# A two-layer expert kernel: the part of each expert layer ahead of its jobs is rebuilt

**Trace summary.** The page is one execution under the profiler, slowest core; times in us unless marked ns, Lnnn a source line. Parts: engine busy times, 40 slices in busy tenths (PEclk is TensorE's granted clock), DMA queues, the critical chain, the costliest instruction groups (busy, mean ns, idle before and its releaser), DMA issues. The chain is left out here.

```text
span 1315.6 us, 22615 instructions
## 1 busy us (share of the span) xinstructions
PE 1141.6 (87%) x7201; PEld 1034.1 (79%) x7201; DVE 906.1 (69%) x1847; ACT 675.6 (51%) x1124; POOL 455.3 (35%) x466
## 2 busy tenths in 40 slices
PE   4899799999997199999999999788998999999930
PEld 4888789998896178888888888687987988889930
DVE  5799756666663467977887786677995566666617
ACT  2454356666663155465556555344434666666610
POOL 3200336777754310211111111121004377777520
PEclk9599999999999589999999999856998999999975
DMA  7100236666662300100000000030003456666529
GB/s 228 64 1 17 68 100 207 196 203 190 191 187 88 133 33 33 33 0 32 32 6 26 1 1 1 14 116 33 0 17 96 155 191 198 200 190 194 174 70 351
DMA packets 88136, 133.91 MB, mean 102 GB/s; under 512 B 9060, under 2 KB 57096, under 8 KB 88072
## 3 DMA queue, kind: packets, MB, share of 16 engines
q1 hardware_dynamic: 68256, 87.84, 20.5%
q0 software_dynamic: 14976, 40.91, 9.8%
q10 hardware_dynamic: 4840, 4.36, 1.0%
HBM read 100.05 MB, written 33.03 MB: 101 GB/s over the span
## 5 line engine op out<-in xcount | busy, mean ns | idle before, releaser
L371 POOL DMA_INDIRECT ffn_rows_in<-xn_rows,slot_tokens x156 | 175.9, 1128 | 255.3 <-issue 247.1
L873 PE MATMUL ffn_out_ps<-ffn_w_hi,ffn_h_hi 128*128 128x256 f32 x880 | 254.1, 289 | 7.8 <-DVE ffn_w_lo L243 7.7
L873 PE MATMUL ffn_out_ps<-ffn_w_lo,ffn_h_hi 128*128 128x256 f32 x880 | 250.2, 284 | 0.0
L873 PE MATMUL ffn_out_ps<-ffn_w_hi,ffn_h_lo 128*128 128x256 f32 x880 | 250.0, 284 | 0.0
L379 POOL DMA_INDIRECT slot_y<-ffn_rows_out,slot_outs x156 | 166.9, 1070 | 155.4 <-DVE ffn_rows_out L596 116.9
L491 ACT ACTIVATE ffn_h_hi<-ffn_h 128x512 fp32r<-128x512 f32 (+1 forms) x248 | 139.5, 585 | 126.7 <-PE ffn_out_ps L873 126.6
L565 DVE TENSOR_TENSOR ffn_h_lo<-ffn_h,ffn_h_hi 128x512 fp32r<-128x512 f32 (+1 forms) x248 | 148.2, 627 | 73.9 <-ACT ffn_h_hi L491 72.3
L873 PEld LDWEIGHTS ffn_out_ps<-ffn_w_hi,ffn_h_hi 128*128 128x128 f32 x880 | 169.9, 193 | 11.0 <-DVE ffn_w_lo L243 8.7
L873 PEld LDWEIGHTS ffn_out_ps<-ffn_w_lo,ffn_h_hi 128*128 128x128 f32 x880 | 170.2, 193 | 0.6
L873 PEld LDWEIGHTS ffn_out_ps<-ffn_w_hi,ffn_h_lo 128*128 128x128 f32 x880 | 169.9, 193 | 0.0
L482 ACT ACTIVATE ffn_h<-ffn_hid_ps,job_b 128x512 f32<-128x512 f32 (+1 forms) x184 | 112.0, 621 | 84.8 <-PE ffn_hid_ps L860 72.5
(11 more groups left out here) (283 smaller groups left out, 2660.5 us busy)
## 6 DMA issues: line engine op xcount, KB each, us to landing
ffn_w_in<-in_rw SPq DMA_DIRECT2D x92, 512.0 KB, 3.6
xn_rows<-ffn_early SPq DMA_DIRECT2D x16, 512.0 KB, 2.9
attn_expert_out<-slot_y SPq DMA_DIRECT2D x8, 1024.0 KB, 5.5
ffn_combine_got<-slot_y SPq DMA_DIRECT2D x8, 1024.0 KB, 9.4
ffn_b_in<-in_rb SPq DMA_DIRECT2D x46, 128.0 KB, 3.9
x<-in_x SPq DMA_DIRECT2D x4, 1024.0 KB, 7.3
out_x<-x ACTq DMA_DIRECT2D x8, 512.0 KB, 9.0
ffn_rows_in<-xn_rows,slot_tokens POOLq DMA_INDIRECT x156, 3.4
```

Source lines behind the costliest of these rows:

```text
L371: pool.indirect_dma_start(rows_in[j.at][:, t, :], None, dram["xn_rows"], bass.IndirectOffsetOnAxis(ap=k.slot_tokens[:, j.cols + t:j.cols + ...
L873: last = pe.matmul(out_ps[:, t // 2, (t % 2) * D:(t % 2 + 1) * D], h[:, c, t * P:(t + 1) * P], w2[:, c, :], start=(c == 0 and n == 0 and t ...
```

**Old kernel.**

| what | value |
|---|---|
| median of 3 runs | 1316.62 us (1316.52 to 1321.37) |
| the profiled execution: its own time | 1317.4 us |
| the profiled execution: span | 1315.6 us |
| TensorE busy in the span | 1141.6 us (87%) |
| VectorE busy | 906.1 us (69%) |
| ScalarE busy | 675.6 us (51%) |
| GpSimd busy | 455.3 us (35%) |
| mean granted TensorE clock | 0.917 of full speed |

**Reference program.**

```python
x = x + 0.5 * ffn(layernorm(x), ...)     # x: 8 x 512 rows of 256, that is T = 4096 tokens
x = x + attention(layernorm(x), ...)
x = x + 0.5 * ffn(layernorm(x), ...)

def ffn(hidden, router_w, router_b, sw1, sb1, sw2, sb2, rw1, rb1, rw2, rb2):   # D = 256, H = 512, E = 8
    flat = hidden.reshape(T, d)
    router_probs = softmax(flat @ router_w + router_b)
    topk_probs, topk_idx = top_k(router_probs, 2)
    weights = zeros_like(router_probs).at[arange(T)[:, None], topk_idx].add(topk_probs)
    shared_out = gelu(flat @ sw1 + sb1) @ sw2 + sb2
    h1 = gelu(einsum('td,edh->teh', flat, rw1) + rb1[None])
    expert_out = einsum('teh,ehd->ted', h1, rw2) + rb2[None]
    return shared_out + einsum('ted,te->td', expert_out, weights)
```

**Modification.**

- The turns of the groups alternate between two pairs of PSUM banks (the pair used for jobs and the pair of the second product's output). The float32 copy in SBUF between turn and split is gone: ScalarE writes the high part straight from PSUM, and VectorE the low part.
- The scaling of the layer norm moves from VectorE to ScalarE, with a shift made by GpSimd. Loops over groups are unrolled.
- The router's weights are split once into high and low parts. Logits come from two float32r products per tile and half of the features, 16 and 8 columns wide, in place of one float32 product. They lie in a PSUM bank of their own; the hidden products get 3 banks in place of 4.
- All turns and logits are issued ahead of the first shared group. The best two experts are found by maximum, tie and index, in place of pairwise comparisons.
- Ranks over all tokens are summed in PSUM by 33 bfloat16 products, in place of two float32 products and a prefix sum on VectorE.
- VectorE names chunk n of the slots ahead of the shared work of group n+2; the slot lists are finished after group 5, and the table of experts after them. The addition of the shared bias moves behind the shared groups, into the jobs.

The core of the diff:

```diff
-        HB = 4
+        HB = 3
...
+        route_ps = ctx.enter_context(nc.psum_tensor(f"{name}_route_ps", [P, 512], F32))
...
+            return (turn_ps, out_ps)[g % 2]
...
+            return hid_ps[:, (KH * at + c) % HB, 0:width]
...
+                    last = act.activation(xn[p][:, t, :], k.x[:, GT * g + t, :], ACT.Identity, scale=rstd[:, p, t:t + 1],
+                                          bias=shift[:, p, t:t + 1])
...
+                act.activation(k.xT_hi[:, :, g * GN:(g + 1) * GN], turn_bufs(g)[:, :, :], ACT.Copy).then_inc(hi_done, 1)
...
+            for g in range(G):
+                if g < G - 1:
+                    scale(g + 1)
+                x_high(g)
+                if g == G - 3:
+                    w.w1_high(act, 0)
...
-                dve.tensor_tensor(k.xT_lo[:, :, at], xT32[p][:, :, :], k.xT_hi[:, :, at].bitcast(F32),
+                dve.tensor_tensor(k.xT_lo[:, :, at], turn_bufs(g)[:, :, :], k.xT_hi[:, :, at].bitcast(F32),
...
+            for g in range(G):
...
+                statistics(g)
+                aggregate(g)
+                if g > 1:
+                    x_low(g - 2)
...
+            highest(best, logits, 0)
...
+            highest(next_best, rest, 1)
+            dve.tensor_tensor(chosen[:, :, :], best[:, :, :], next_best[:, :, :], ALU.add).then_inc(chosen_done, 1)
+            low(0)
...
+            for n in range(CHUNKS):
+                name_slots(n)
...
+                shared(n + 2)
+            dve.wait_ge(chunk_found, CHUNKS)
...
+            def route(g):
+
+                pe.wait_ge(lo_done, g + 1)
+                for t in range(GT * g, GT * (g + 1)):
+                    for kd in range(KD):
+                        toks = slice(t * P, (t + 1) * P)
+                        pe.matmul(logit_ps[:, t, :, :].rearrange("p n e -> p (n e)"), k.xT_hi[:, kd, toks],
+                                  k.router_parts[:, kd, :, :].rearrange("p n e -> p (n e)"), start=(kd == 0), stop=False,
+                                  skip_group_check=True)
+                        last = pe.matmul(logit_ps[:, t, 0, :], k.xT_lo[:, kd, toks], k.router_parts[:, kd, 0, :],
+                                         start=False, stop=(kd == KD - 1), skip_group_check=True)
+                last.then_inc(logits_done, 1)
...
+            def count():
+
+                pe.wait_ge(chosen_done, 1)
+                pe.matmul(route_ps[:, 0:TE], k.earlier[:, :], chosen[:, :, :].rearrange("p t e -> p (t e)"),
+                          start=True, stop=False, skip_group_check=True)
+                for ahead in range(1, TILES + 1):
+                    last = pe.matmul(route_ps[:, ahead * E:TE + E], k.ones_b[:, :],
+                                     chosen[:, 0:TILES + 1 - ahead, :].rearrange("p t e -> p (t e)"),
+                                     start=False, stop=(ahead == TILES), skip_group_check=True)
+                last.then_inc(counted, 1)
...
+            turn_x(0)
+            turn_x(1)
+            for g in range(2, G):
+                turn_x(g)
+                route(g - 2)
+            route(G - 2)
+            route(G - 1)
+            pe.wait_ge(w.w1_split, 1)
+            shared_first(0)
+            count()
             pe.wait_ge(w.w2_split, 1)
-            first(group(1), 1, False)
             second(0, False)
...
+            shared_first(1)
             for n in range(CHUNKS):
...
+                shared_first(n + 2)
+                second(n + 1, True)
                 find_slots(n)
...
+            shared_first(G - 2)
+            second(G - 3, True)
+            shared_first(G - 1)
             second(G - 2, True)
             turn(Job(0, 0), False)
```

More of the change, by code:

```diff
@@ L105 @@
 NEVER = -1e4
+OUT_OF_REACH = -3e38
 def wait_apart(eng, k, sem, value):
@@ L129, in constants @@
         all_ones = ctx.enter_context(nc.sbuf_tensor("all_ones", [P, E, E], F32))
+        earlier = ctx.enter_context(nc.sbuf_tensor("earlier_f", [P, P], F32))
+        router_split = ctx.enter_context(nc.semaphore("router_split"))
         block = ctx.enter_context(nc.Block())
@@ L189, in _ @@
             pool.wait_ge(zeroed, 10)
-            pool.affine_select(out=k.earlier[:, :], in_=k.ones[:, :], compare_op=ALU.is_ge, fill=0.0, base=-1,
+            pool.affine_select(out=earlier[:, :], in_=k.ones[:, :], compare_op=ALU.is_ge, fill=0.0, base=-1,
                                pattern=[[1, P]], channel_multiplier=-1).then_inc(built, 1)
@@ L204, in _ @@
         def _(dve):
+            dve.wait_ge(small_in, 80)
+            dve.tensor_copy(k.router_parts[:, :, 0, :], k.router_w[:, :, :]).then_inc(router_split, 1)
+            dve.wait_ge(router_split, 1)
+            dve.tensor_tensor(k.router_parts[:, :, 1, :], k.router_w[:, :, :], k.router_parts[:, :, 0, :].bitcast(F32), ALU.subtract)
+            dve.wait_ge(built, 3)
+            dve.tensor_scalar(k.earlier[:, :], earlier[:, :], 1.0, None, ALU.mult)
+            dve.tensor_scalar(k.ones_b[:, :], k.ones[:, :], 1.0, None, ALU.mult)
             dve.wait_ge(turned, 1)
@@ L269, in ffn @@
             early_bufs = [early.enter_context(nc.sbuf_tensor(f"{name}_early{n}", [P, width], F32))
-                          for n, width in enumerate((GT * D, GT * D, GT * D, GT * D, E * TILES * E))]
+                          for n, width in enumerate((GT * D, GT * D, GT * D, GT * D))]
         jobT_hi, jobT_lo = sb("jobT_hi", [P, KD, SLOTS], F32R), sb("jobT_lo", [P, KD, SLOTS], F32R)
@@ L295, in ffn @@
         xn = [area(b, 0, GT, D) for b in early_bufs[0:2]]
-        xT32 = [area(b, 0, KD, GN) for b in early_bufs[2:4]]
         TE = TILES * E
[L298 to L301, removed]
+        logits, best, next_best, probs = (area(early_bufs[2], n * TE, TILES, E) for n in range(4))
+        tie, rest = (area(early_bufs[3], n * TE, TILES, E) for n in range(2))
+        slot = rest
+        picked = area(early_bufs[3], 2 * TE, 2, TE).rearrange("p a (t e) -> p a t e", e=E)
+        chosen = sb("chosen", [P, TILES, E], BF16)
         owned_b1 = sb("owned_b1", [P, JOBS, KH, E])
-        beats = early_bufs[4][:, :].rearrange("p (j t e) -> p j t e", j=E, e=E)
         stats = sb("stats", [P, 2, GT, 6])
@@ L350, in _, with rsqrt @@
         def _(pool):
-            pool.memset(beats[:, :, :, :], 0.0).then_inc(diag_zero, 1)
-            def rsqrt(g, p):
+            def rsqrt(g):
+                p = g % 2
+                if g > 1:
+                    pool.wait_ge(xn_done, g - 1)
                 wait_apart(pool, k, agg_done, g + 1)
                 pool.tensor_scalar(var_eps[:, p, :], mean_var[:, p, :, 1], EPS, None, ALU.add).then_inc(eps_done, 1)
-                pool.wait_ge(eps_done, g + 1)
+                pool.tensor_scalar(shift[:, p, :], mean_var[:, p, :, 0], -1.0, None, ALU.mult).then_inc(eps_done, 1)
+                pool.wait_ge(eps_done, 2 * g + 1)
                 pool.tensor_tensor(rstd[:, p, :], var_eps[:, p, :], k.neg_half[:, 0:GT], ALU.pow).then_inc(rstd_done, 1)
-            with pool.Fori(0, G // 2) as j:
-                rsqrt(2 * j, 0)
-                rsqrt(2 * j + 1, 1)
+                pool.wait_ge(eps_done, 2 * g + 2)
+                pool.wait_ge(rstd_done, g + 1)
+                pool.tensor_tensor(shift[:, p, :], shift[:, p, :], rstd[:, p, :], ALU.mult).then_inc(shift_done, 1)
+            for g in range(G):
+                rsqrt(g)
             w.w1_low(pool, 0)
@@ L398, in _ @@
             sp.dma_start(w.w2_in[:, :, :], dram["sw2"].rearrange("(k p) d -> p k d", p=P)).then_inc(w.w2_loaded, 16)
-            def keep(g, p):
+            for g in range(G):
                 sp.wait_ge(xn_done, g + 1)
[L402 to L406, removed]
+                sp.dma_start(xn_groups[g], xn[g % 2][:, :, :]).then_inc(kept[g % 2], 16)
             def one(ap, i):
@@ L444, in _, with scale, x_high @@
         def _(act):
-            def copy(g, p, reuse):
-                act.wait_ge(x_turned, g + 1)
[L447 to L466, removed]
+            def scale(g):
+                p = g % 2
+                if g > 1:
+                    act.wait_ge(x_turned, g - 1)
+                    act.wait_ge(kept[p], 16 * (g // 2))
+                act.wait_ge(shift_done, g + 1)
+                for t in range(GT):
+                    last = act.activation(xn[p][:, t, :], k.x[:, GT * g + t, :], ACT.Identity, scale=rstd[:, p, t:t + 1],
+                                          bias=shift[:, p, t:t + 1])
+                last.then_inc(xn_done, 1)
+            def x_high(g):
+                act.wait_ge(x_turned, g + 1)
+                act.activation(k.xT_hi[:, :, g * GN:(g + 1) * GN], turn_bufs(g)[:, :, :], ACT.Copy).then_inc(hi_done, 1)
             def w1_high(n, i):
@@ L475, in w2_high, with hidden @@
                 w.w2_high(act, n)
-            def hidden(bias, i, reuse, width=GN):
+            def hidden(bias, i, at, reuse, width=GN):
                 for c in range(KH):
@@ L507, in job @@
                 i = G + j.number
```

(206 more changed lines are left out.)

56 lines of the change are left out of this document (18 added, 38 removed).

**Outcome.** The edit hardly moved the run time (-0.35%).

Over 20 runs each, the changed kernel takes 1315.03 us (1310.67 to 1316.86) and the kernel before 1318.91 us (1315.76 to 1321.83). The ratio is 0.9965, with a 95% interval of 0.9957 to 0.9974: faster by 0.35%, where 2% was forecast. The profiled execution has a span of 1312.3 us, against 1315.6.

What follows compares the result with a forecast made beforehand. The prediction took TensorE, full at a clock of 0.50, to bound the front of both expert layers. Fronts -16, waits for gathered rows and half clock -14, given back +6: -24 us, so 1292 us, range 1276 to 1306.

Steps and rivals of the forecast that it cites:

- TensorE bounds the front: Front of both expert layers: TensorE is full, 10.00 of 10 us at a clock of 0.50.
- the front would lose 8 us a layer: Front of each expert layer: 8 us taken, between some 5 us and about 13 us, by the cost of one-pass weight loads.
- the 5 us: Front of each layer: if weight loads cost as now, only waits at first and last groups go, some 5 us.
- ScalarE stays below either pace: Front: ScalarE, with a 1.06 us split and about 1.5 us for four scalings, stays below 5.2 or 3.8 us per group.
- the better case: Front: if a one-pass load takes half, a group takes 3.8 us and the front loses about 13 us.
- the waits for gathered rows go, and some half clock with them, 14 us in all: Behind the shared groups: waits of 5.2 and 4.0 us and most of the half clock behind them go, 8 and 6 us.
- the shared groups give back 6 us: About 3 us a layer come back: 33 small count products and a wait for the first naming of slots.
- The feared way to a slower kernel: Jobs: three hidden banks make each of 46 wait about 1 us for the first gelu, 1338 us; chance of slower 0.05.

**Why the prediction was wrong.**

The forecast was 1292 us (1276 to 1306); 1315.03 us was measured. The main cause lies in the front of each expert layer, where all tokens are normalised, turned and routed ahead of the first shared group. TensorE is the limit there, at half clock, and the change leaves it the same amount of work, 64 turns and 128 logit instructions per layer: the fronts lost 0.8 us in all where 16 were forecast. Behind the shared groups the change wins 12.6 us, of which 7.5 us come back inside them.

- **That TensorE bounds the front** was right. With half of the logit products left out the kernel took 1294.2 us, 21 us less.
- **That the front would lose 8 us a layer** is the step that failed. It averaged two cases: weight loads of one-pass products costing as before (5 us a layer, from waits at the first and last groups) or half (13 us). The runs show the first: a float32 product put back in the place of the two one-pass products took 27.4 us per layer, the same as before the change, and moved the start of the shared groups by less than 0.2 us. The trace of before had the sign of it: one-pass and float32 weight loads are both recorded with 0.33 us at half clock. The Trainium skill, page "TensorE: Matmul & The Clock Gate", section "LDWEIGHTS (loading the stationary operand)", says that a load's time goes by the columns of the stationary operand. This trace is in line with it, as all of these loads have 128 columns and stand 0.213 us apart, but none of the edits changed the columns.
- **Even the 5 us did not come.** From first turn to first shared product layer 2 became 3.1 us shorter, nearly all of it in TensorE's waits (11.1 to 8.1 us with the one ahead of the first turn, which stayed at 7), and layer 1 2.3 us longer. The prediction did not see that the new order gives TensorE no logits ahead of the third turn, while the scaling for that turn waits for the store of the first rows: TensorE stands idle 4.9 us in layer 1, as long as its waits inside the front of before together (4.8 us). With the logits issued one group sooner the kernel took 1308.87 us, 6 us less, and the front of layer 1 became 3.0 us shorter. Layer 1 also lost a stretch at full clock: before, the records grant 1.00 from 32.3 to 35.7 us, and 32 logit instructions took 4.3 us there; after, all stood 0.213 us apart, which makes 6.8 us for 32. The trace after has its 1.00 from 20.6 to 24.0 us, where TensorE stood idle but for 0.1 us.
- **That ScalarE stays below either pace** missed in a part. The four scalings of a group took 2.07 us, not the estimated 1.5, and with half of the logit products left out TensorE waited 4.7 us for scaled rows inside the front of layer 2. The fronts then lost 10.0 and 8.8 us, which suggests that the 13 us of the better case were too many as well.
- **That the waits for gathered rows go, and some half clock with them, 14 us in all,** was nearly right: behind the shared groups 6.3 and 4.5 us went, and the first job's first products in layer 1 became 1.7 us shorter at a better clock. Those of layer 2 became 0.1 us shorter. The same 2.5 us wait for the split stands ahead of both, and no run shows why half clock followed in one layer alone. Together 12.6 us.
- **That the shared groups give back 6 us** was right in kind, and a little low: 4.2 and 3.3 us, 7.5 in all. The 33 count products take 2.2 us where the two float32 ones took 1.1. The larger part is the first naming of slots, for which TensorE waits 3.6 us in each layer (before, it waited 1.8 us for the third naming), with slower products behind it (7.4 us for 24 in layer 2 where 5.7 is usual). With only the first one-hot products moved behind the next shared product the kernel took 1302.63 us, 12 us less, and its shared groups 94.6 us in each layer.
- **The feared way to a slower kernel**, three banks for the hidden products stalling each of the 46 jobs by 1 us, did not show: TensorE's gaps among the jobs are 0.5 to 1.1 us in the kernel after and 0.5 to 0.8 before, once in a cycle of three jobs, and 3.8 us in both ahead of each layer's last product.

The sum by the trace: -0.8 us in the fronts, +7.5 in the shared groups, -10.8 up to the first jobs, -1.8 in them, -5.9 us for both layers; 2.6 us came back elsewhere, and 3.3 us of span are left. Whether the weight load or the issue of an instruction sets the 0.213 us was not separated.

**What to carry to other kernels.**

When a full engine bounds a stage, count its instructions and the spacing of their starts in the trace, and ask whether the change lowers either; here another kind of product with few moving columns (16 and 8) saved nothing, as just as many weight loads followed at the same spacing. When work is reordered, look at what the full engine still has to do at each of its waits: here two moves of one call each, the logits one group sooner and the first one-hot products later, came with 6 and 12 us less, more than the 3.9 us of the whole change. A wait removed at the end of a chain can come back at an earlier link: the waits for gathered rows went, and TensorE waits 3.6 us in each layer for a naming of slots, where one such wait of before was 1.8 us.

**What the runs showed of the hardware.**

The same 2.5 us of idle TensorE ahead of a first job was followed by 24 products in 5.7 us or in 7.3 to 7.4 us: slow in both layers of before, in layer 2 alone after the change and with float32 logits, in layer 1 alone with the logits sooner and with half of them, in neither with the one-hot products later. What decides it no run shows, and each kernel was traced once, so a difference of 1.6 us at such a place is not to be credited to an edit until it is seen more than once.

A clock of 1.00 in a window can also mean that no clock was recorded there. With the logits sooner, the window of layer 1's front from 27 to 62 us reads 1.00, while its logit instructions stand 0.213 us apart, as where the records read 0.50. The first clock record of that trace stands at 62.8 us, and the view counts a stretch ahead of the first record as full. There the spacing of like instructions tells the level. In the kernel before, where the first record stands at 32.3 us and reads 1.00, the timeline of weight loads has both levels in layer 1 (32 loads in 6.95 us, 16 in 1.90 us):

```profile
21.93 6.95 PEld L839 LDWEIGHTS ffn_turn_ps<-router_w,ffn_early 128*128 128x128 f32 x32
...
32.19 1.90 PEld L839 LDWEIGHTS ffn_turn_ps<-router_w,ffn_early 128*128 128x128 f32 x16
```
